# Attention and channel mix on eight cores: packed loads, an early activation, and a reordered TensorE queue

### What does this kernel compute?

```python
xn  = layernorm(z)                                 # no scale or shift
zn  = layernorm(xn) * ln_w + ln_b
q, k, v = split(zn @ W_qkv + b_qkv)                # 16 heads of 8
msa = softmax(q @ k.T / sqrt(8)) @ v               # per head, 512 keys
attn = xn + msa @ W_proj + b_proj
x_prev = shift xn by one token
xr  = mu_r * xn + (1 - mu_r) * x_prev
xk  = mu_k * xn + (1 - mu_k) * x_prev
ffn = sigmoid(xr @ W_r.T) * (square(relu(xk @ W_k.T)) @ W_v.T)
out = z + attn + ffn
```

### What was edited?

Column constants and the first half of z come in one transfer; the second half of z and the weights of q and k, laid out on the host as the two pairs need them, in a second. The weights are no longer scaled by `GROW`; the scale and shift of the norm are, on ScalarE, in an activation that waits only for the first transfer, and v is divided by it. The banks of zn, k and v swap O and J, so that the second pair's projection into J no longer waits for v. The products with v from number 8 on stand a slot earlier, beside the receptance product, which goes to slot 12. In the output, TensorE adds y_part by a product with the identity matrix into the same sum; ScalarE and VectorE then copy only.

```diff
-C_ALL = C_LOW + 2
+C_SCALED = C_MU
+C_ALL = 16
...
-    2: ("qk",), 3: (0,), 4: (1,), 5: (2,), 6: (3,), 7: ("xn_t",), 8: (4,), 9: (5,), 10: (6,), 11: ("ffn_k",), 12: (7,),
-    13: ("ffn_r",), 14: (8,), 15: ("ffn_v",), 16: (9,), 17: (10,), 18: (11,), 19: (12,), 20: (13, 14, 15, "proj"),
+    2: ("qk",), 3: (0,), 4: (1,), 5: (2,), 6: (3,), 7: ("xn_t",), 8: (4,), 9: (5,), 10: (6,), 11: ("ffn_k",), 12: (7, "ffn_r"),
+    13: (8,), 14: (9,), 15: ("ffn_v",), 16: (10,), 17: (11,), 18: (12,), 20: (13, 14, "y_part", 15, "proj"),
...
-        ZN_BANK = (J, O)
-        K0 = (J, O)
-        V_BANK = J
+        ZN_BANK = (O, J)
+        K0 = (O, J)
+        V_BANK = O
...
@@ block.sync
-            for i in range(2):
-                sp.dma_start(z_sb[:, tiles_of(i), :], z_tok[:, tiles_of(i), :]).then_inc(s_z[i], 16)
-            sp.dma_start(w_sb[:, 0:W_V, :], w_all[:, 0:W_V, :]).then_inc(s_w_qk, 16)
-            sp.wait_ge(s_z[1], 16)
-            sp.dma_start(w_sb[:, W_V:, :], w_all[:, W_V:, :]).then_inc(s_w, 16)
+            split = C_ALL + HTILES * D
+            sp.dma_start(in_sb[:, 0:split], cols_z).then_inc(s_cols_z, 16)
+            sp.dma_start(in_sb[:, split:], z_w).then_inc(s_z_w, 16)
+            sp.wait_ge(s_z_w, 16)
+            sp.dma_start(w_sb[:, :, :], w_rest).then_inc(s_w, 16)
...
@@ block.scalar
-            act.dma_start(col_sb[:, :], cols).then_inc(s_cols, 16)
-            act.wait_ge(s_cols, 16)
+            act.wait_ge(s_cols_z, 16)
+            nc.scalar.activation(scaled[:, :], col_sb[:, 0:C_SCALED], ACT.Copy, scale=GROW).then_inc(s_cols, 1)
+            nc.scalar.activation(one_minus_mu[:, :], col_sb[:, C_MU:C_MU + 2], ACT.Copy, scale=-1.0, bias=1.0)\
+                .then_inc(s_cols, 1)
+            act.wait_ge(s_cols, 1)
+            nc.scalar.activation(b_q_low[:, :], b_q[:, 0:1], ACT.Copy, scale=low).then_inc(s_cols, 1)
+            act.wait_ge(s_cols, 3)
...
             act.wait_ge(s_proj0, 1)
-            nc.scalar.activation(y_sb[:, tiles_of(0), :], bank[:, J, 0:HT], ACT.Copy).then_inc(s_y_copied, 1)
+            nc.scalar.activation(y_sb[:, tiles_of(0), :], bank[:, J, 0:HT], ACT.Copy).then_inc(s_y0, 1)
+            at, t = LAST_Y[0]
+            act.wait_ge(s_proj, 1)
+            nc.scalar.activation(y_sb[:, t, :], bank[:, at, 0:P], ACT.Copy).then_inc(s_y, 1)
...
@@ block.tensor
+            def start_y(at, t, to):
+                nc.tensor.matmul(bank[:, at, tile(to)], ident[:, :], y_part[:, t, :], start=True, stop=False)
+
+            def end_y(at, t, to):
+                return nc.tensor.matmul(bank[:, at, tile(to)], msa_T[:, tile(t)], w_proj, start=False, stop=True)
...
                 if name == "qk":
-                    pe.wait_ge(s_w_second, 2)
-                    pe.wait_ge(s_v, 1)
+                    pe.wait_ge(s_k_pair, len(FIRST_KEYS))
...
                     pe.wait_ge(s_msa_T, 1)
-                    by_tokens(J, msa_T, w_proj, range(HTILES), 0).then_inc(s_proj0, 1)
+                    for t in range(HTILES):
+                        start_y(J, t, t)
+                        mm = end_y(J, t, t)
+                    mm.then_inc(s_proj0, 1)
+                elif name == "y_part":
+                    pe.wait_ge(s_yp, 1)
+                    for at, t in LAST_Y:
+                        start_y(at, t, 0)
...
-                by_tokens(at, msa_T, w_proj, range(t, t + 1), 0).then_inc(s_proj, 1)
+                end_y(at, t, 0).then_inc(s_proj, 1)
...
@@ block.vector
-            dve.wait_ge(s_yp, 1)
-            for n, (at, t) in enumerate(LAST_Y):
-                dve.wait_ge(s_proj, n + 1)
-                nc.vector.tensor_tensor(y_sb[:, t, :], bank[:, at, 0:P], y_part[:, t, :], ALU.add).then_inc(s_y, 1)
...
+            at, t = LAST_Y[1]
+            dve.wait_ge(s_proj, 2)
+            nc.vector.tensor_copy(y_sb[:, t, :], bank[:, at, 0:P]).then_inc(s_y, 1)
...
@@ block.gpsimd
-            pool.wait_ge(s_w_qk, 16)
-            for x in range(2):
-                nc.gpsimd.tensor_scalar(*first_weights(x), GROW, 0.0, ALU.mult, ALU.add).then_inc(s_w_first, 1)
...
-            for x in range(2):
-                nc.gpsimd.tensor_scalar(*second_weights(x), GROW, 0.0, ALU.mult, ALU.add).then_inc(s_w_second, 1)
...
-            nc.gpsimd.tensor_tensor(y_sb[:, tiles_of(0), :], y_sb[:, tiles_of(0), :], y_part[:, tiles_of(0), :], ALU.add)\
-                .then_inc(s_y0, 1)
```

More of the change, by code:

```diff
@@ L50 @@
 C_BQ, C_LNW, C_LNB, C_MU, C_LOW = 0, NG + 1, NG + 2, NG + 3, NG + 5
-C_ALL = C_LOW + 2
-W_Q, W_K, W_V, W_PROJ, W_R, W_FK, W_FV = range(7)
+C_SCALED = C_MU
+C_ALL = 16
+W_V, W_PROJ, W_R, W_FK, W_FV = range(5)
 AFTER_STEP = {
-    2: ("qk",), 3: (0,), 4: (1,), 5: (2,), 6: (3,), 7: ("xn_t",), 8: (4,), 9: (5,), 10: (6,), 11: ("ffn_k",), 12: (7,),
-    13: ("ffn_r",), 14: (8,), 15: ("ffn_v",), 16: (9,), 17: (10,), 18: (11,), 19: (12,), 20: (13, 14, 15, "proj"),
+    2: ("qk",), 3: (0,), 4: (1,), 5: (2,), 6: (3,), 7: ("xn_t",), 8: (4,), 9: (5,), 10: (6,), 11: ("ffn_k",), 12: (7, "ffn_r"),
+    13: (8,), 14: (9,), 15: ("ffn_v",), 16: (10,), 17: (11,), 18: (12,), 20: (13, 14, "y_part", 15, "proj"),
 }
@@ L61, with build @@
 FIRST_PARTS = ((0, range(0, GH), 0), (GH, range(0, 2), 1), (0, range(2, GH), 1))
-def build(nc, z, w_all, cols, rows, out):
+def build(nc, cols_z, z_w, w_rest, rows, out):
     with ExitStack() as ctx:
@@ L70, in sem @@
             return ctx.enter_context(nc.semaphore(name))
-        z_sb = sb("z_sb", [P, NT, D])
-        w_sb = sb("w_sb", [P, 7, D])
+        in_sb = sb("in_sb", [P, C_ALL + (NT + 3) * D])
+        col_sb = in_sb[:, 0:C_ALL]
+        z_sb = in_sb[:, C_ALL:C_ALL + NT * D].rearrange("p (t d) -> p t d", t=NT)
+        w_qk = in_sb[:, C_ALL + NT * D:].rearrange("p (x d) -> p x d", x=3)
+        w_sb = sb("w_sb", [P, 5, D])
         w_v, w_proj, w_rT, w_kT, w_vT = (w_sb[:, i, :] for i in (W_V, W_PROJ, W_R, W_FK, W_FV))
-        col_sb = sb("col_sb", [P, C_ALL])
-        ln_w, ln_b = (col_sb[:, i:i + 1] for i in (C_LNW, C_LNB))
         low, low_k = (col_sb[:, C_LOW + i:C_LOW + i + 1] for i in range(2))
@@ L84, in build @@
         one_minus_mu = sb("one_minus_mu", [P, 2])
-        b_q = sb("b_q", [P, 1 + NG])
+        scaled = sb("scaled", [P, C_SCALED])
+        b_q = scaled[:, C_BQ:C_BQ + 1 + NG]
+        ln_w, ln_b = (scaled[:, i:i + 1] for i in (C_LNW, C_LNB))
         b_q_low = sb("b_q_low", [P, 1])
-        w_first = sb("w_first", [P, 2, P])
-        w_second = sb("w_second", [P, P])
         bn = sb("bn", [P, NT, 6])
@@ L149, in build @@
         XS, XJ, XO = 0, 4, 6
-        s_z = [sem(f"z_half{i}_loaded") for i in range(2)]
-        s_w_qk = sem("w_q_and_w_k_loaded")
+        s_cols_z = sem("columns_and_first_half_of_z_loaded")
+        s_z_w = sem("second_half_of_z_and_w_q_and_w_k_loaded")
+        s_z = (s_cols_z, s_z_w)
         s_w = sem("other_weights_loaded")
-        s_cols = sem("column_constants_loaded")
         s_rows = sem("row_constants_loaded")
@@ L160, in build @@
         s_v_ones = sem("ones_of_v_set")
-        s_bias = sem("bias_of_q_and_mu_steps_done")
-        s_w_first = sem("weights_of_first_pair_done")
-        s_w_second = sem("weights_of_second_pair_done")
+        s_cols = sem("steps_of_scaled_columns_done")
         s_bn = sem("bn_stats_done")
@@ L197, in build @@
         s_proj = sem("proj_of_last_tiles_done")
-        s_y_copied = sem("proj_of_first_half_copied")
         s_y0 = sem("y_of_first_half_done")
@@ L269, in first_weights, with second_weights, weights_of_head @@
         def first_weights(x):
[L272 to L279, removed]
+            return w_qk[:, x, :]
+        def second_weights():
+            return w_qk[:, 2, :]
+        def weights_of_head(x, g, j):
+            pair, g2 = divmod(g, PAIR_G)
+            at = CW * j + DH * (g2 if pair == 0 else PAIR_G * x + g2)
+            return w_qk[:, 2 if pair else x, at:at + DH]
         def again_if_needed(eng):
@@ L291, in _ @@
         def _(sp):
-            z_tok = z.rearrange("(p t) d -> p t d", t=NT)
             out_tok = out.rearrange("(p t) d -> p t d", t=NT)
-            for i in range(2):
-                sp.dma_start(z_sb[:, tiles_of(i), :], z_tok[:, tiles_of(i), :]).then_inc(s_z[i], 16)
-            sp.dma_start(w_sb[:, 0:W_V, :], w_all[:, 0:W_V, :]).then_inc(s_w_qk, 16)
-            sp.wait_ge(s_z[1], 16)
-            sp.dma_start(w_sb[:, W_V:, :], w_all[:, W_V:, :]).then_inc(s_w, 16)
+            split = C_ALL + HTILES * D
[3 more added lines that the diff above has]
+            sp.dma_start(w_sb[:, :, :], w_rest).then_inc(s_w, 16)
             sp.dma_start(row_sb[:, :, :], rows.partition_broadcast(P)).then_inc(s_rows, 16)
@@ L328, in _ @@
                 zn_turned(i)
-            act.wait_ge(s_bias, 2)
             for i in range(2):
@@ L357, in _ @@
                     act.wait_ge(s_x_max, 2 * e + 2)
-                    nc.scalar.activation(probs[:, 0:NT, :], probs[:, 0:NT, :], ACT.Exp, scale=SCALE).then_inc(s_x_probs, 1)
```

(65 more changed lines are left out.)

### What does the profiler show before the change?

The page is one execution under the profiler, slowest core; times in us unless marked ns, Lnnn a source line. Parts: engine busy times, 40 slices in busy tenths (PEclk is TensorE's granted clock), DMA queues, the critical chain, the costliest instruction groups (busy, mean ns, idle before and its releaser), DMA issues.

```text
span 46.6 us, 899 instructions; the slowest of 8 cores (46.1 to 46.6 us)
## 1 busy us (share of the span) xinstructions
PE 40.1 (86%) x330; PEld 19.5 (42%) x330; DVE 28.4 (61%) x91; ACT 33.5 (72%) x31; POOL 10.8 (23%) x24
## 2 busy tenths in 40 slices
PE   1999993995994999999999999999899999993610
PEld 1999871892653411215112322728222143632400
DVE  0039830099999799987989996700650190759630
ACT  0000069664899999999999999999999999923000
POOL 3984999000000497000000005300000000001400
PEclk9999999999999999999999999999999999999999
DMA  0494750000000000000000000000000000000050
GB/s 0 95 215 56 262 108 1 0 0 0 0 0 0 14 7 0 0 0 0 0 0 0 0 0 0 0 0 0 0 14 0 0 0 0 0 0 0 0 204 21
DMA packets 1155, 1.16 MB, mean 25 GB/s; under 512 B 256, under 2 KB 1024, under 8 KB 1152
## 3 DMA queue, kind: packets, MB, share of 16 engines
q1 hardware_dynamic: 1008, 1.11, 9.4%
q10 hardware_dynamic: 144, 0.01, 0.2%
HBM read 0.86 MB, written 0.26 MB: 24 GB/s over the span
## 4 chain that ended last, share of the span: by engine, by line
PE 37%; ACT 33%; DVE 16%; issue 9%; DVEq 0%; ACTq 0%
ACT probs L344 27%; PE bank L417 15%; PE bank L461 10%; PE bank L423 5%; PE bank L396 4%; ACT L318 3%; DVE k_st L590 2%; DVE k_hi L579 2%; DVE q_st L590 2%; DVE q_pair L571 2%; DVE k_pair L583 2%; ACT gate L348 2%; DVE v_sb L669 2%; ACT zn_T L318 1%; PE bank L471 1%
## 5 line engine op out<-in xcount | busy, mean ns | idle before, releaser
L344 ACT ACTIVATE probs<-bank 128x1536 f32<-128x1536 f32 (+1 forms) x21 | 27.4, 1480 | 0.1
L417 PE MATMUL bank<-probs,v_sb 128*32 128x512 f32 (+1 forms) x160 | 16.9, 517 | 0.0
L461 PE MATMUL bank<-const-float32-0.0 128*128 128x128 f32 x30 | 6.2, 382 | 1.0 <-PEq L856 1.0
L461 PEld LDWEIGHTS bank<-const-float32-0.0 128*128 128x128 f32 x30 | 6.0, 295 | 1.0 <-issue 1.0
L388 PE MATMUL bank<-q_st,k_st 32*128 32x512 f16 x44 | 5.9, 384 | 0.0
L318 ACT ACT_TABLE_LOAD x1 | 1.3, 1283 | 6.2 <-PE bank L471 6.2
L417 PEld LDWEIGHTS bank<-probs,v_sb 128*32 128x32 f32 x160 | 3.7, 108 | 4.5 <-issue 3.6
L388 PEld LDWEIGHTS bank<-q_st,k_st 32*128 32x128 f16 x44 | 1.5, 90 | 9.2 <-ACT probs L344 7.5
L616 DVE STREAM_TRANSPOSE o_T<-bank 128x512 f32<-128x512 f32 x3 | 2.1, 716 | 3.5 <-PE bank L417 3.5
L828 POOL TENSOR_TENSOR y_sb<-y_sb,y_part 128x256 f32<-128x256 f32 x1 | 0.7, 727 | 13.4 <-ACT y_sb L351 13.4
L825 POOL TENSOR_TENSOR k_act<-k_relu 128x512 f32<-128x512 f32 x1 | 1.0, 1042 | 10.0 <-DVE k_relu L698 10.0
(11 more groups left out here) (73 smaller groups left out, 51.0 us busy)
## 6 DMA issues: line engine op xcount, KB each, us to landing
w_sb<-w_all SPq DMA_DIRECT2D x1, 320.0 KB, 3.0
z_sb<-z SPq DMA_DIRECT2D x2, 128.0 KB, 2.3
out<-y_sb SPq DMA_DIRECT2D x2, 128.0 KB, 1.9
w_sb<-w_all SPq DMA_DIRECT2D x1, 128.0 KB, 3.7
row_sb<-rows SPq DMA_DIRECT2D x1, 128.0 KB, 3.5
col_sb<-cols ACTq DMA_DIRECT2D x1, 5.5 KB, 2.5
```

Of the source, the lines that this page charges most:

```text
L344: nc.scalar.activation(probs[:, at:at + TRIO, tokens], bank[:, first:first + TRIO, tokens], ACT.Exp, scale=EXP_SCALE, bias=-SHIFT).then_in ...
L417: mm = nc.tensor.matmul(bank[CW * j:CW * (j + 1), at, 0:columns.stop - columns.start], v_sb[:, kt, GH * g + j, :], probs[:, slot(GH * u + ...
L461: nc.tensor.matmul(bank[:, A + i % 2, 0:P], zeros, zeros, start=True, stop=True)
```

### What were the times without the change?

| what | value |
|---|---|
| time, median of 3 runs | 50.11 us (48.41 to 51.26) |
| profiled execution: its time, its span | 48.45 us, 46.6 us |
| PE busy | 40.1 us (86%) |
| ScalarE (ACT) busy | 33.5 us (72%) |
| VectorE (DVE) busy | 28.4 us (61%) |
| GpSimd (POOL) busy | 10.8 us (23%) |
| exponentials of steps, on the chain of waits | 27.4% of the span |
| later ones of them on that chain, starts | 26.86, 28.19, 29.52 us |
| last exponential ends, last v product ends | 41.03, 41.72 us |
| granted TensorE clock, cores | 0.981 to 1.000 |

### What was expected?

ScalarE's exponentials, one every 1.33 us, were taken as the bound from the first projection on. Terms -0.46, -0.15, +0.40, +0.33 and -0.20 summed to -0.1 us; forecast 49.9 us, between 48.3 and 50.9.

### What happened to the run time?

The edit cost 11.9% of the run time.

The changed kernel takes 54.61 us (median of 4 runs, 54.36 to 55.35), the kernel before 49.52 us beside it; the ratio is 1.119, with a 95% interval of 1.092 to 1.147. The forecast was next to no change: 49.9 us, at most 50.9.

What follows compares the result with a forecast made beforehand.

Steps and rivals of the forecast that it cites:

- the sum: Whole kernel: -0.46 - 0.15 + 0.40 + 0.33 - 0.20 = -0.1 us, under half a per cent.
- the step that put the landing of z's second half at about 4.2 us: Head: from another 320 KB transfer's 3.0 us, landing at about 4.2 us; second statistics 0.35 us later than 3.91.
- the strongest way to the other side: Head: packed second load lands at 5.3 us, all behind starts later, time 51.2 us; slower by over 2% had chance 0.16.
- The head: Up to the first projection: table load off the path, but late statistics and warm-up products leave 0.46 us won, not 1.28.
- The middle: Slot 12, with a v product and the receptance product: step 13's scores end near 29.9, wanted at 29.5; 0.4 us lost.
- the earlier projection: Second pair's projection, earlier in PE's order: saves 0.15 us where ScalarE waited near 16 us.
- The tail: Output stage: identity products ahead of the last product cost 0.33 us; dropped adds and copies on two engines save 0.2.
- the copies: Tail: VectorE and GpSimd adds go and the last two copies run on two engines, 0.2 us saved.

### Why was the prediction wrong?

**The main cause of the loss was in no term of the sum: TensorE's branch over the exact path, at the very end, takes 3.5 to 4.1 us on every core instead of 0.38 us.** The exact path is code for rare inputs, which both kernels skip here. The four identity products, of four instructions each, less three waits, put the branch 13 instructions further down TensorE's program. With nothing but 13 idle-time instructions added to the kernel before, it took 51.89 us, a ratio of 1.067 (1.058 to 1.076), and its branch 3.5 to 3.9 us; with the output stage of before put back into the changed kernel the branch took 0.38 us again. Three products (12 instructions) more in the skipped path did nothing (48.42 us, branch 0.38 us), 52 instructions ahead of the branch cost less than 13 (50.31 us, branch 1.6 to 2.3 us), since the fetch of the 16 KB block then began ahead of the branch. In every kernel with the slow branch the branch ended 1.3 to 1.6 us after that block had come. The forecast ended its sum at the output stage; the control instructions behind it had no term, and so were taken to cost what they had cost.

On the slowest cores the span grew by 6.0 us, from 46.6 to 52.6. The first exponential starts 1.7 us later (12.88 for 11.15), the exponentials together take 0.1 us more, the way from the last of them to the flag 0.5 us more, and the branch 3.7 us more.

The Trainium skill, in Runtime: NRT & Kernel Launch, section Instruction fetch mechanics, says that engines fetch their code in blocks of 16 KiB, the next one while the present one runs, and that a taken branch to code outside the fetched window stalls for a fetch. The trace agrees with the block and the stall: the instruction queue has three packets of 16 KB in the span of the changed kernel, the third 1.0 us after the slow branch has begun, and two in the kernel before. The rule does not by itself tell the two kernels apart, though: both branches skip the same exact path, and one of them took 0.38 us. What differed was the branch's own place.

**The second cause is the step that put the landing of z's second half at about 4.2 us, and the second statistics 0.35 us later than before.** The second half of z shares a transfer, and so a semaphore, with 192 KB of weights. The statistics that wait for it started at 5.1 to 5.6 us on six of eight cores, and at 4.0 and 4.4 on the other two (3.9 before on the slowest core). The estimate took the 3.0 us of the one 320 KB transfer before; this one took 4.1. The trace before had the better warning: there the third transfer of the queue, only 128 KB, landed 3.7 us after its issue. The forecast named this as the strongest way to the other side, at 51.2 us, within a chance of 0.16 for slower by over 2%, but priced it only as a shift. It cost more, as TensorE idled over the wait and its clock was granted at half (0.50) for about 3.4 us: the four first projections took 3.5 us instead of 2.0. Three cores of one execution of the changed kernel with the output stage of before show the parts: the first exponential starts at 9.96 us with the load in time, at 11.54 with it late, and at 13.11 with it late and the clock at half afterwards, so 1.6 us for the landing and another 1.6 for the clock. With z's second half in its own transfer the kernel took 52.02 us, a ratio to before of 1.072 against 1.119 for the whole change, so the shared transfer costs about 2.4 us.

**The head otherwise went as forecast.** The forecast was that taking the table load of 1.28 us off the path wins only 0.46 us, with the second statistics at 4.26 us and the first projection at 7.64 instead of 8.10. With z's second half in its own transfer, on the slowest core, the statistics started at 4.38 us and the projection at 7.49. Where the load was sooner, more was won: over the cores the projection started at 6.65 to 7.59 us (7.69 to 8.14 before).

**The middle was right in kind and size:** the scores behind the doubled slot 12 come late, forecast 0.4 us, measured a wait of 0.39 us of ScalarE. With the 0.15 us that the earlier projection was to win, 0.25 us more was forecast from the first exponential to the last; it is 0.27 us more (30.16 for 29.89) on every core that had no late load.

**The tail was mis-sized.** Forecast were 0.33 us lost to two identity products of 0.27 us each ahead of the last product with v, and 0.20 us won by the copies. The two products took 0.71 us, and the last product with v ended 1.45 us after the last exponential instead of 0.69: 0.76 us lost. From there to the flag it took 3.0 us instead of 3.3: 0.27 us won. The net is a loss of 0.5 us, where 0.13 was forecast.

**What is left without the two causes:** with z's second half in its own transfer and the output stage of before, the kernel takes 48.03 us, 0.989 of before (0.985 to 0.994), or 0.5 us less. The terms of the head and the middle alone gave 0.21 us less (-0.46, -0.15 and +0.40); the head won more than its term of 0.46, as the first exponential of the slowest core starts 0.6 us sooner (10.56 for 11.15). The sum's -0.1 us gives 50.0 us from 50.11, not 49.9, and its way to the other side 51.1, not 51.2; neither matters here. The range (48.3 to 50.9) missed by what it left out.

### What carries over to other kernels?

Where a kernel ends in a branch or a barrier that every engine must reach, read the control instructions behind the last store in the trace as well, before and after; adding 13 instructions to an engine's program moved that end by over 3 us with no change in any result. If such a jump is seen, add a few idle instructions to the old kernel: it tells place from work in one run. Count the blocks on the instruction queue too: here three in the span went with the slow branch, two with the fast one, on every core of every kernel.

Don't let data that starts the longest chain share a semaphore with data that is wanted later: the last packet sets it, and an engine that idles meanwhile may pay a second time through its clock.

### What was not expected of the hardware?

- One conditional branch of TensorE took 0.37 to 0.38 us, 1.57 to 2.31 us or 3.46 to 4.07 us, by how many instructions stand ahead of it: 684 or 687, 739, and 700 in the traces. Exactly where the border lies, and why the branch ends only 1.3 to 1.6 us after the block has come (0.9 to 1.7 us of packet time), is not settled by these runs. All these kernels give a prefetch hint for this branch at the head of TensorE's program (BRANCH_PREFETCH_HINT at 0.9 us, both before and after); it did not spare them the wait. What it does where the branch takes 0.38 us was not tried.
- The same 320 KB transfer, at the same place in the queue of every core, let its reader go at 4.0 us on one core and at 5.6 us on another of the same execution, with only two packets moving in between on the slowest core, at 4.8 us. What held the last packets was not tried.
- In the changed kernel with the output stage of before, two cores of one execution with the second statistics at 5.5 us got different clocks: 0.50 on one between 9 and 11 us, 1.00 on the other, where the warm-up products had lasted a little longer (TensorE busy for 0.22 and 0.61 us between 5 and 6 us). A third core, busy for 0.59 us in that time, has 1.00 on record too, but its four first projections took 3.62 us, as at half clock, for 1.89 at full; whether its clock was half without the record of it is not settled, so read the length of the products beside the record.
